# Latent attention: groups of three tiles with the value products one group behind, and maxima copied out of PSUM

## The edit

The four blocks of scores in a row become groups of three tiles each. A group's value products come after the scores of the next group, across the border of a row too. The units of maxima stand ahead of each tile's scores instead of behind them, as 5, 5, 6 and 5 units in the four groups, and the last group of a row makes the first five units of the row after the next. The maxima are turned at the start of the fourth group, into bank 2 instead of bank 0, and VectorE first copies them to SBUF (`turned_maxima`) and makes the two products of `qM` from there; unit 2 waits for this copy. The output of the row before is turned into bank 2 at the start of the third group. The buffers `w` go from eight to six, `av_done` counts every tile, and some ScalarE copies and a load move.

```diff
@@ -1647,12 +1647,11 @@
-    ROUND = KT // 2
-    AHEAD = 2
-    UNREAD = ROUND + AHEAD
-    AFTER = ((2, 1, 2, 2), (2, 1, 2, 1))
-    BETWEEN = ((2, 2), (2, 2))
-    OUT, TURN = 1, 3
+    GROUP = 3
+    GROUPS = KT // GROUP
+    UNREAD = 2 * GROUP
+    UNITS = ((2, 2, 1), (2, 2, 1), (2, 2, 2), (2, 2, 1))
+    OUT_BANK, MAX_BANK = 2, 2
     G8 = NH * S
     GH = G8 // 2
     QTL = G8 // 128
@@ -1683,6 +1682,7 @@
         mask, mask_came = n.mask, n.mask_came
         mx = n.mx
         parts = a.sb("parts", [128, 3, QTL])
+        turned_maxima = a.sb("turned_maxima", [MAX_ROWS, 128])
         rec = a.sb("rec", [128, QTL])
         osb = a.sb("osb", [128, QTL, DC])
         if magnitudes is not None:
@@ -1699,9 +1699,9 @@
         spare = psS[:, :, :, :].rearrange("p u h n -> p (u h) n")
         qh_ready, ql_ready = n.qh_ready, n.ql_ready
         max_scores, max_ready, maxima_ready = n.max_scores, n.max_ready, n.maxima_ready
-        names = ("cleared", "max_turned", "row_ready",
+        names = ("cleared", "max_turned", "max_copied", "row_ready",
                  "scores_done", "exp_done", "av_done", "rec_ready", "o_ready", "out_turned", "out_taken")
-        (cleared, max_turned, row_ready,
+        (cleared, max_turned, max_copied, row_ready,
          scores_done, exp_done, av_done, rec_ready, o_ready, out_turned, out_taken) = (a.sem(x) for x in names)
         with nc.Block() as block:
@@ -1729,10 +1729,10 @@
                             n.load_columns(sp, 2 * p + 2)
                             n.load_columns(sp, 2 * p + 3)
                     if b + 2 < B:
-                        n.load_rows(sp, b + 2)
                         if b % 2 == 0 and p < NPAIR:
                             n.store_whole(sp, p)
                         n.store_edges(sp, b + 2)
+                        n.load_rows(sp, b + 2)
             @block.gpsimd
             def _(pool):
@@ -1751,7 +1751,7 @@
                         n.low_keys(pool, p)
                     n.turn_rows(pool, b + 1)
                     n.scale_rows(pool, b + 1)
-                    wait_from(pool, av_done, b * KT // 2)
+                    wait_from(pool, av_done, b * KT)
                     n.add_rows(pool, b + 1)
                     if b % 2 == 0 and p < NPAIR:
                         n.differ_keys(pool, p)
@@ -1784,7 +1784,7 @@
                 def turn_maxima(b):
                     pe.wait_ge(maxima_ready, b + 1)
-                    pe.transpose(psW[0:MAX_ROWS, 0, 0:128], mx[:, b % 2, :], g.ident[:, :]).then_inc(max_turned, 1)
+                    pe.transpose(psW[0:MAX_ROWS, MAX_BANK, 0:128], mx[:, b % 2, :], g.ident[:, :]).then_inc(max_turned, 1)
                 def scores(b, t):
                     if t == 0:
@@ -1820,69 +1820,71 @@
                         for r in range(0, 128, 64):
                             last = pe.matmul(sums[r:r + 64, c, :], w[(b * KT + t) % UNREAD][:, queries_of(c, r):queries_of(c, r) + 64], val[b % 2][:, t, :],
                                              start=(t == 0 and c == 0), stop=(t == KT - 1), tile_position=(0, r), skip_group_check=True)
-                    if t % 2:
-                        last.then_inc(av_done, 1)
+                    last.then_inc(av_done, 1)
                 def turn_output(b):
                     pe.wait_ge(o_ready, b + 1)
                     for c in range(0, LAST, 2):
-                        pe.transpose(psW[:, 0, c * 64:c * 64 + 128], osb[:, c:c + 2, :].rearrange("p c n -> p (c n)"), g.ident[:, :])
+                        pe.transpose(psW[:, OUT_BANK, c * 64:c * 64 + 128], osb[:, c:c + 2, :].rearrange("p c n -> p (c n)"), g.ident[:, :])
                     for e in range(2):
-                        last = pe.matmul(psW[e * 64:e * 64 + 64, 0, LAST * 64:GH], osb[:, LAST, :], g.ident[:, e * 64:e * 64 + 64],
+                        last = pe.matmul(psW[e * 64:e * 64 + 64, OUT_BANK, LAST * 64:GH], osb[:, LAST, :], g.ident[:, e * 64:e * 64 + 64],
                                          start=True, stop=True, tile_position=(0, e * 64))
                     last.then_inc(out_turned, 1)
                 made = 0
-                def some_maxima(count, turned=0):
+                def some_maxima(count, given=0, turned=0):
                     nonlocal made
                     for _ in range(count):
                         b, x = 1 + made // NX, made % NX
-                        if b == B:
+                        if b >= B:
                             return
-                        if turned and x % 3 == 0:
-                            pe.wait_ge(out_taken, turned)
+                        if given and x % 3 == OUT_BANK:
+                            pe.wait_ge(out_taken, given)
+                        if turned and x % 3 == MAX_BANK:
+                            pe.wait_ge(max_copied, turned)
                         score_for_max(b, x)
                         made += 1
-                def two_ahead(b, half, turned=0):
-                    for i in range(AHEAD):
-                        scores(b, half * ROUND + i)
-                        some_maxima(BETWEEN[half][i], turned)
+                def score_group(b, k, given=0, turned=0):
+                    for i in range(GROUP):
+                        some_maxima(UNITS[k][i], given, turned)
+                        scores(b, k * GROUP + i)
+
+                def attend_group(b, k):
+                    for i in range(GROUP):
+                        attend(b, k * GROUP + i)
                 keep_busy(pe, g, psO[:, 0:128], 6)
                 if not n.maxima_made:
                     scores_for_max_alone()
                 turn_maxima(0)
-                two_ahead(0, 0)
+                some_maxima(sum(UNITS[-1]), 0, 1)
                 for b in range(B):
-                    for half in range(2):
-                        for i in range(AHEAD, ROUND):
-                            scores(b, half * ROUND + i)
-                            some_maxima(AFTER[half][i - AHEAD], b if half else 0)
-                        for i in range(ROUND):
-                            attend(b, half * ROUND + i)
-                            if half == 0 and i == TURN:
-                                if b:
-                                    wait_from(pe, max_ready, NX + made)
-                                    turn_output(b - 1)
-                                two_ahead(b, 1, b)
-                            if half == 1 and b + 1 < B:
-                                if i == OUT:
-                                    turn_maxima(b + 1)
-                                if i == TURN:
-                                    two_ahead(b + 1, 0)
+                    for k in range(GROUPS):
+                        given, turned = b if k == 2 else 0, b + 2 if k == GROUPS - 1 and b + 1 < B else 0
+                        if turned:
+                            turn_maxima(b + 1)
+                        if given:
+                            wait_from(pe, max_ready, NX + made)
+                            turn_output(b - 1)
+                        score_group(b, k, given, turned)
+                        if k:
+                            attend_group(b, k - 1)
+                        elif b:
+                            attend_group(b - 1, GROUPS - 1)
+                attend_group(B - 1, GROUPS - 1)
                 turn_output(B - 1)
             @block.scalar
             def _(act):
                 def take_output(b):
                     act.wait_ge(out_turned, b + 1)
-                    act.copy(q[:, :, b * S:(b + 1) * S], psW[:, 0, 0:GH].rearrange("p (j s) -> p j s", s=S)).then_inc(out_taken, 1)
+                    act.copy(q[:, :, b * S:(b + 1) * S], psW[:, OUT_BANK, 0:GH].rearrange("p (j s) -> p j s", s=S)).then_inc(out_taken, 1)
                 def exp(b, t):
                     act.wait_ge(scores_done, b * KT + t + 1)
-                    wait_from(act, av_done, (b * KT + t - UNREAD) // 2 + 1)
+                    wait_from(act, av_done, b * KT + t - UNREAD + 1)
                     act.activation(w[(b * KT + t) % UNREAD][:, :].rearrange("p (h n) -> p h n", h=2), psS[0:KP, t % 2, :, 0:GH], ACT.Exp).then_inc(exp_done, 1)
                 n.high_queries(act, q, 1)
@@ -1890,13 +1892,13 @@
                     p = b // 2 + 1
                     for t in range(KT):
                         exp(b, t)
-                        if t == ROUND - 1:
+                        if t == GROUP - 1:
                             if b + 2 < B:
                                 n.high_queries(act, q, b + 2)
                             if b % 2 == 0 and p < NPAIR:
                                 n.whole_keys(act, p)
-                            if b:
-                                take_output(b - 1)
+                        if t == 2 * GROUP - 1 and b:
+                            take_output(b - 1)
                         if t == KT - 1 and b % 2 == 0 and p < NPAIR:
                             n.high_keys(act, p)
                 take_output(B - 1)
```

(19 more changed lines are left out.)

## What the kernel has to compute

```
kv_rope = kv_c * cos[None] + _rotate_half(kv_c) * sin[None]
q_r = jnp.einsum('bshq,hqr->bhsr', q_big, W_qr)
k_r = jnp.einsum('bld,hdr->bhlr', kv_rope, W_kr)
scores = jnp.einsum('bhsr,bhlr->bhsl', q_r, k_r)
attn = jax.nn.softmax(scores, axis=-1)
ctx_c = jnp.einsum('bhsl,bld->bhsd', attn, kv_rope)
```

## Baseline

| | before |
|---|---|
| median of 3 runs | 1506.4 us (1505.91 to 1507.56) |
| the profiled execution | 1505.62 us |
| its span | 1503.8 us |
| mean granted TensorE clock | 0.984 |
| TensorE matmul busy | 1428.9 us (95%) |
| VectorE busy | 876.4 us (58%) |
| ScalarE busy | 677.6 us (45%) |
| GpSimd busy | 664.5 us (44%) |
| 630 reductions of score maxima (L1909) | 385.4 us |
| 384 exponentials (L1886) | 342.0 us |
| 10752 value matmuls (L1821) | 348.3 us |

### One profiled run, no edit

How to read it: one execution, slowest core, us unless ns; L and a number is a source line. 1 busy time by engine, 2 the same in 40 slices (tenths; PEclk the granted TensorE clock), 3 DMA queues, 4 the chain that set the end, 5 groups by cost and what they waited for, 6 DMA issues and landing times. The chain is left out here.

```text
span 1503.8 us, 41448 instructions
## 1 busy us (share of the span) xinstructions
PE 1428.9 (95%) x18048; PEld 1112.1 (74%) x18060; DVE 876.4 (58%) x1634; ACT 677.6 (45%) x1005; POOL 664.5 (44%) x480
## 2 busy tenths in 40 slices
PE   7899899999999998889998999999999999888998
PEld 4584688888888876676666888888888779755566
DVE  6953666676767627876557666666665163486112
ACT  4544454555555434552114555555554334355221
POOL 1207666475756100734965755666561036121001
PEclk9999999999999999999998999999999999999999
DMA  7244244533553023024031454244530120163202
GB/s 169 92 114 107 76 111 110 127 85 92 117 122 97 8 99 94 34 79 114 21 83 47 110 122 108 68 102 105 124 73 8 64 68 0 49 268 122 72 25 67
DMA packets 56868, 133.64 MB, mean 89 GB/s; under 512 B 17276, under 2 KB 34236, under 8 KB 55952
## 3 DMA queue, kind: packets, MB, share of 16 engines
q1 hardware_dynamic: 55920, 129.15, 33.0%
q0 software_dynamic: 768, 1.84, 0.4%
HBM read 87.54 MB, written 5.51 MB: 62 GB/s over the span
## 5 line engine op out<-in xcount | busy, mean ns | idle before, releaser
L1909 DVE TENSOR_REDUCE latent_parts<-latent_psW 128x1 f32<-128x500 f32 x630 | 385.4, 672 | 203.8 <-PE latent_psW L1771 198.8
L1886 ACT ACTIVATE latent_w<-latent_psS 125x896 f32<-125x896 f32 x384 | 342.0, 918 | 282.4 <-PE latent_psS L1805 148.1
L1821 PEld LDWEIGHTS latent_psO<-latent_val,latent_w 125*64 125x64 f32 x10752 | 326.5, 138 | 36.9 <-issue 23.3
L1821 PE MATMUL latent_psO<-latent_val,latent_w 125*64 125x65 f32 x10752 | 348.3, 223 | 0.0
L1771 PE MATMUL latent_psW<-latent_keys,latent_qh 64*128 64x500 f32 x630 | 175.6, 406 | 0.0
L1116 POOL TENSOR_TENSOR latent_rawT<-latent_rawT,latent_ropeT 128x1000 f32<-128x1000 f32 x48 | 110.3, 2326 | 136.3 <-DMA latent_rawT<-in_ctx_cols 102.6
L1799 PE MATMUL latent_psS<-latent_qh,latent_keys 64*125 64x448 f32 x768 | 166.5, 418 | 2.2 <-ACT latent_w L1886 1.6
L1805 PE MATMUL latent_psS<-latent_ql,latent_keys 64*125 64x448 f32 x768 | 146.3, 364 | 0.2 <-issue 0.2
L1802 PE MATMUL latent_psS<-latent_qh,latent_keys 64*125 64x448 f32 x768 | 145.8, 365 | 0.0
L1771 PEld LDWEIGHTS latent_psW<-latent_keys,latent_qh 64*128 64x128 f32 x630 | 92.2, 185 | 30.8 <-DVE latent_parts L1909 20.2
L1799 PEld LDWEIGHTS latent_psS<-latent_qh,latent_keys 64*125 64x125 f32 x768 | 74.6, 182 | 41.1 <-ACT latent_w L1886 25.4
(11 more groups left out here) (438 smaller groups left out, 2373.3 us busy)
## 6 DMA issues: line engine op xcount, KB each, us to landing
latent_keys<-latent_keys SPq DMA_DIRECT2D x96, 375.0 KB, 4.9
latent_rawT<-in_ctx_cols SPq DMA_DIRECT2D x32, 375.0 KB, 7.2
latent_rawT<-in_ctx_cols SPq DMA_DIRECT2D x64, 187.5 KB, 7.3
latent_raw<-in_ctx SPq DMA_DIRECT2D x32, 375.0 KB
experts_wgu<-in_L_gu SPq DMA_DIRECT2D x8, 1024.0 KB, 15.1
ffn_wdn<-in_L_dn SPq DMA_DIRECT2D x8, 512.0 KB, 8.3
latent_lanes<-in_L_lanes SPq DMA_DIRECT2D x32, 96.0 KB, 3.5
latent_ropeT<-in_rope_kT SPq DMA_DIRECT2D x4, 750.0 KB, 10.5
```

The costliest lines, as they stand in the source:

```text
L1821: last = pe.matmul(sums[r:r + 64, c, :], w[(b * KT + t) % UNREAD][:, queries_of(c, r):queries_of(c, r) + 64], val[b % 2][:, t, :], start=( ...
L1886: act.activation(w[(b * KT + t) % UNREAD][:, :].rearrange("p (h n) -> p h n", h=2), psS[0:KP, t % 2, :, 0:GH], ACT.Exp).then_inc(exp_done, 1)
L1909: dve.tensor_reduce(parts[:, m, j:j + 1], psW[:, x % 3, 0:THIRD], X, ALU.max).then_inc(max_ready, 1)
```

## Measured

Run time went up by 8.2%.

The changed kernel takes 1630.96 us (median of four runs, 1627.27 to 1632.7) against 1506.93 us before (four runs too): a ratio of 1.082 with a 95% interval of 1.080 to 1.084, or 124 us more. The profiled execution has a span of 1630.2 us and a mean granted TensorE clock of 0.956, against 0.984 before.

The account below looks back on a forecast made before the run. TensorE was taken to bound both attentions, losing time to VectorE's freeing of banks. Waits of 2.75 us a row instead of 1.05, over 28 rows, add 47 us: 1550 us predicted, range 1527 to 1564 us.

Parts of the forecast that it names:

- the waits for banks: Per row of both attentions, TensorE waiting for VectorE to free psW banks: 2.75 us lost instead of 1.05.
- TensorE bounds the attention, and what it loses is waiting for VectorE to free a bank.: Both attentions: a row takes TensorE 24.3 us, about 23.2 without waits for VectorE to free one of three banks.
- In the fourth group the maxima are turned just before, unit 3 has to wait for unit 0 behind copy and products, 1.4 us.: Fourth group: unit 0 is reduced about 2.65 us after the turn, unit 3 wanted at 1.2; TensorE waits 1.4 us.
- In the second group the division of the finished row costs a wait of 0.7 us; the other groups lose 0.2 and 0.45.: Second group: fourth unit wanted at 1.0 us, gets its bank at 1.7; other groups lose about 0.2 and 0.45 us.
- The two products take 1.39 us in all.: Fourth group, after the turn and copy: VectorE's two products take 1.39 us in all, delaying unit 0's reduction.
- The strongest case for a gain: Even groups let VectorE catch up, first three groups' waits vanish: about 1490 us; chance of faster by over 0.2%: 0.09.
- 28 rows x 1.7 us is 47 us.: Some 14 rows in each of two layers lose 1.7 us more each through waits: 47 us more in all.

## Afterwards

### Why the prediction was wrong in size

The forecast was 1550 us, with a range of 1527 to 1564 us, and it rested on waits of TensorE for banks alone. In what follows, a unit is one matmul of the next row's maxima, which VectorE reduces out of one of three banks. The turn is the transposition of the finished maxima, behind which VectorE makes the two products that spread them. The fourth group is the group of three tiles of scores, with five units, that stands right behind the turn.

**The main cause.** The change copies the turned maxima to SBUF, so the two products that spread them have both inputs in SBUF, and in 12 of the 28 rows between the second and the last turn of each attention they then wait for GpSimd's products over the keys. A pair of products took 1.39 us in all rows before and 3.52 to 4.99 us in these 12 rows after (and 3.15 us in one more row, at the start of the second attention). In one of these rows TensorE waited 4.24 us where it waited 1.43 in a row without the meeting, and its granted clock stood at 0.50 behind that wait. With the products reading PSUM again and all else as changed, the kernel took 1572.6 instead of 1631.0 us: 58 of the 124 us lost. The copy alone, put into the kernel before with its old order, cost 74 us (1581.0 us). The Trainium skill, page "SBUF — State Buffer", section "Who interferes with whom", says that a VectorE instruction with two SBUF inputs contends with a GpSimd instruction that reads SBUF, because its second input comes through a read interface that the two share, and that the one that comes second waits until the other ends. The traces agree: VectorE's two products ended 0.55 and 0.58 us after the ends of GpSimd's, and with GpSimd's products over the keys in halves the pairs took 2.3 to 3.4 us. With one input in PSUM, at the same moment of GpSimd's work, they took 1.39 us.

**The second cause, which was forecast in kind and too small.** The other 66 us are there although no product waits for GpSimd. Undisturbed rows then take 25.67 us against 24.24, 1.43 us more, where 1.7 us more had been forecast from the waits for banks. 28 x 1.43 is 40 us. The 28 rows lost 52.5 us, so 12.5 us lie in rows that are longer than 25.67 us: six of them, in which the granted clock was at half for a time, have 9 us of it. The other 13 us lie outside these 28 rows, at the borders of the attentions, for which the forecast had no term; what makes them was not looked for. The smaller parts of the change (six buffers `w`, the moved copies and load) were not tried by themselves.

Step by step:

- *TensorE bounds the attention, and what it loses is waiting for VectorE to free a bank.* Right: 88.8 us of TensorE's idle time ahead of the units end with a reduction.
- *In the fourth group the maxima are turned just before, unit 3 has to wait for unit 0 behind copy and products, 1.4 us.* Right for the rows that do not meet GpSimd: 1.43 us measured. The cause is the order on VectorE: with the two products put behind the reductions of the five early units the fourth group took 3.13 us instead of 4.60, and the kernel 1561.3 us; a row of the second attention then took 24.77 us, 0.5 us more than before the change. The copy was taken at 0.2 us and took 0.28, and 0.20 us more passed between copy and products.
- *In the second group the division of the finished row costs a wait of 0.7 us; the other groups lose 0.2 and 0.45.* The sum came out near, the terms did not. In a short row the second group took 3.26 us (314.61 to 317.87) and the third 3.53 us (321.21 to 324.74), where three tiles without waits are 3 x 0.94 = 2.82 us, so 0.44 and 0.71 us were lost; the first group lost nothing (3.13 us, with two more pairs of matmuls in it). That is 1.15 us instead of 1.35. A short row of 26.79 us, less a gap of 0.86 us in its value products that nothing in the forecast stands for, is 25.9 us, and 24.3 + 1.7 = 26.0 had been forecast; this closeness is in part luck.
- *The two products take 1.39 us in all.* This is the step that failed. The duration was read from rows in which one input lay in PSUM, and carried over to a product with both in SBUF. The diff says so in one line, and the profile before said that GpSimd was busy 44% of the time. The strongest case for a gain even had "products from SBUF run faster" in it: with nobody in their way they take the same 1.39 us, and with GpSimd in their way up to 4.99. Without this failure the kernel takes 1572.6 us, which is still 9 us above the upper end of the forecast, 1564 us, so this step alone did not decide the range.
- *28 rows x 1.7 us is 47 us.* The sum put at nothing what a wait does to the clock and what happens at the borders of the attentions (9 us in the rows with the slower clock and 13 us outside the rows, in the kernel whose products read PSUM). In the long row the slower clock cost 2.61 us on top of the 2.81 us of longer wait. It was also a sum of one kind of row, where the trace has two that alternate.

### What to carry to other kernels

When a change moves an operand from PSUM to SBUF, look at what the other engine does at that moment, not only at the duration of the instruction. In this kernel a VectorE product with both inputs in SBUF took up to 2.67 us, as long as the GpSimd instruction that it met (2.73 us), where it takes 0.68 us alone. So leave one input in PSUM, or put it where nobody waits for it.

When two engines hand a few buffers back and forth, write down the order on the consumer: what stands between the producer's first unit and its release is what the producer's unit N+1 waits for. Here moving two products behind five reductions was worth 70 us, although the products still took 2.0 to 4.5 us in 30 of 32 rows.

An average over the rows of a loop can hide that they alternate; take the time of each turn.

### What the runs showed of the hardware

- A product of 32 x 512 elements on VectorE took 0.68 us whether its input was in PSUM or in SBUF; beside GpSimd's product over 128 x 1000 elements (2.3 us) a single one took up to 2.67 us. GpSimd lost too: of its three products there the first took 2.31 us and the two behind it 2.73 and 2.76 us, and the three took 7.74 instead of 6.90 us.
- The granted clock fell behind waits of TensorE much shorter than 4 us, in some rows and not in others. In the kernel whose products read PSUM TensorE waited 0.92 us for the products and 0.22 us for a bank, and the score matmuls behind that took 0.57 us instead of 0.37 (first three lines). In another row of the same kernel the waits were as long, and the matmuls behind them took 0.37 us (last three lines). The clock fell in 6 of 28 rows of that kernel; what sets them apart is not shown:

```profile
319.60 0.49 PE L1771 MATMUL latent_psW<-latent_keys,latent_qh 64*128 64x500 f32 x1 [0.92 <-DVE latent_qM L1931]
320.31 0.78 PE L1771 MATMUL latent_psW<-latent_keys,latent_qh 64*128 64x500 f32 x1 [0.22 <-DVE latent_parts L1911]
...
320.90 0.57 PE L1799 MATMUL latent_psS<-latent_qh,latent_keys 64*125 64x448 f32 x1
...
1021.19 0.49 PE L1771 MATMUL latent_psW<-latent_keys,latent_qh 64*128 64x500 f32 x1 [0.93 <-DVE latent_qM L1931]
1021.90 0.49 PE L1771 MATMUL latent_psW<-latent_keys,latent_qh 64*128 64x500 f32 x1 [0.22 <-DVE latent_parts L1911]
...
1022.24 0.37 PE L1799 MATMUL latent_psS<-latent_qh,latent_keys 64*125 64x448 f32 x1
```

- Ahead of nine turns of the changed kernel, each at the start of a long row, TensorE stands for 0.2 to 0.9 us in the value products with nothing that the profile names as its cause (5.2 us on that line of the page, all put down to "issue"). The cause is open.
